# V products in column halves, six gather slots, and the attention pairs written out in place of a loop

## The chip, the cores and the metric

One core of a Trainium2 chip runs the whole program in one launch. The metric is the device time of the launch in microseconds. Three runs of the kernel before gave 2260.9, 2261.88 and 2269.76 us; their median, 2261.88 us, is the time to compare with.

## The reference, cut to what matters

The input is `(4, 1024, 128)` in fp32: 4 sequences, 4096 tokens, 128 features. Six residual stages follow each other, each on a layer norm of the running sum:

```python
x = x + 0.5 * L0_ffn(layernorm(x))     # quantised 128x128 linear
x = x + L0_attn(layernorm(x))          # 16 heads of 8, all 1024 keys
x = x + 0.5 * L0_ffn(layernorm(x))
x = x + 0.5 * L1_ffn(layernorm(x))     # mixture of 8 experts, 128 -> 512 -> 128
x = x + L1_attn(layernorm(x))
x = x + 0.5 * L1_ffn(layernorm(x))
```

In the mixture each expert takes the 256 tokens of a sequence that score highest for it, so there are 4 x 8 = 32 units (sequence, expert) of 256 tokens, and each result is added back to its token's row with its weight.

## The kernel before, in words

The engines each have one instruction stream, written by hand, and meet at semaphores. The change touches the two attention stages and the two mixture stages.

**Attention.** Heads are taken two at a time: 32 pairs for each stage (`PAIRS`). A pair has 16 units (`UNITS_A`), a unit being one of the two heads and one block of 128 rows. For each unit:

- TensorE makes the "maximum" scores of 128 queries against 1024 keys (L713, two matmuls of 512 columns) into one of two double banks, 8 units ahead of their use. VectorE reduces them to a negated row maximum (L1098, 128x1024) and so frees the double bank (`a_free`). GpSimd and a TensorE transpose (L737, at unit `TURN` = 11) turn a pair's maxima into rows that go into the query operand.
- TensorE makes the "key" scores (L719, two matmuls of 512 columns, keys on the partitions) into a ring of three banks, and ScalarE takes the exponential of each (L601) and frees the bank (`c_free`). Maximum scores use one half of the array's rows, key scores the other, so that the two can run side by side. In the stream they alternate: maximum, key, maximum, key. These four are called a fill below.
- In every even unit TensorE multiplies the exponentials of the key tile `LAG` = 2 behind with V (L727): four fp32 matmuls of 512 columns in four column groups of the array, which show as eight instructions, into bank 7 (`AV_BANK`). These are called a V block below. After a pair's last V block, which stands in unit 2 of the next pair, ScalarE copies bank 7 out (L576, its unit 3) and TensorE waits for that copy at unit 4.

The pairs are the steps `step(it, s)` with pair `4 * it + s`. Pairs 0 to 3 and 28 to 31 are written out. Pairs 4 to 27 are six passes of a hardware loop (`Fori(1, PAIRS // 4 - 1)`) on SyncE, ScalarE, TensorE and VectorE, so there are five jumps back in each attention stage. GpSimd's pairs are written out already.

**Mixture.** Unit `v` goes through: gather of its rows from DRAM by GpSimd (L301, two indirect DMAs into slot `v % 4` of `xg`), transpose on TensorE (L894), copy by VectorE (L1252), first product (L905), Gelu on ScalarE (L630), second product (L916), weighting by VectorE into slot `v % 4` of `yg` (L1261), and two indirect DMAs of GpSimd that add the rows to the running sum in DRAM (L306). GpSimd's own order sets the rhythm: four gathers first, then for each `v` a wait for `y_ready`, the adds of `v`, and the gather of `v + 4`. TensorE's order is

```python
for w in range(-2, UNITS):
    turn_rows(w + 2)     # waits for the gathered rows of w + 2
    hidden(w + 1)
    back(w)
```

so the rows of `w + 2` must have landed before TensorE gets to the second product of `w`.

Of the kernel before, what the change touches and what calls it, by code (L numbers as in the profile page):

```python
# [12 lines left out]
def build(nc, x_in, attn0_w, attn0_wo, ffn_w, attn1_w, attn1_wo, bias_cols, gate_w, w1, w2, bias_rows, out, upto=6):  # L13
    fp32, bf16, fp16, i32 = mybir.dt.float32, mybir.dt.bfloat16, mybir.dt.float16, mybir.dt.int32
    ALU, ACT, AX = mybir.AluOpType, mybir.ActivationFunctionType, mybir.AxisListType.X

    P = 128
    B, N, D = x_in.shape
    T = B * N // P
    TB = N // P  # L20
    H, DH = 16, D // 16
    HALF = N // 2
    PAIRS = B * H // 2
# [5 lines left out]
    CT = CAP // P  # L29
# [15 lines left out]
    with ctx:  # L45
# [50 lines left out]
        def bank(k, n=1):  # L96
            return PS[:, 512 * k:512 * (k + n)]
# [42 lines left out]
        hid = R5[:, 0:2 * FT * CAP].rearrange("p (r f c) -> p r f c", r=2, f=FT)  # L140
        o = 2 * FT * CAP
        ROW = D + E
        xg = R5[:, o:o + 4 * CT * ROW].rearrange("p (r c d) -> p r c d", r=4, c=CT)
        o += 4 * CT * ROW
        xgT = R5[:, o:o + 2 * CAP].rearrange("p (r c) -> p r c", r=2)
        o += 2 * CAP
        yg = R5[:, o:o + 4 * CT * D].rearrange("p (r c d) -> p r c d", r=4, c=CT)
# [21 lines left out]
        if len(AT) < 2:  # L169
# [1 line left out]
        ME = [sems(f"moe{n}", "ready", "t_full", "t_free", "cmp", "count",  # L171
                   "thr")
              for n in range(upto > 3 and 1 + (upto > 5))]
        U = sems("unit", "x_full", "x_ready", "h_full", "h_ready", "y_full", "y_ready", w_in=2, rows_in=4, added=B, x_back=B)
        UNITS = B * E
        STAGES = [("ffn", 0), ("attn", 0), ("ffn", 1), ("moe", 0), ("attn", 1), ("moe", 1)][:upto]

# [18 lines left out]
        def exps_of(kt, i):  # L196

            return pexp[kt % 4 // 2][:, 2 * (kt % 2) + i, :]
# [33 lines left out]
        def _(pool):  # L232
# [31 lines left out]
            for kind, n in STAGES:  # L264
# [26 lines left out]
                if kind == "moe":  # L291
                    S = ME[n]
                    total = sums_of(n)

                    def column(v, c):
                        b, e = unit(v)
                        return bass.IndirectOffsetOnAxis(ap=index[:, e % 4, b, e // 4, c:c + 1], axis=0)

                    def gather(v):
                        for c in range(CT):  # L300
                            nc.gpsimd.indirect_dma_start(out=xg[:, v % 4, c, :], out_offset=None, in_=hd[:, :],  # L301
                                                         in_offset=column(v, c)).then_inc(U["rows_in"][v % 4], 16)

                    def add(v):
                        for c in range(CT):
                            nc.gpsimd.indirect_dma_start(out=total, out_offset=column(v, c), in_=yg[:, v % 4, c, :],  # L306
                                                         in_offset=None, compute_op=ALU.add
                                                         ).then_inc(U["added"][unit(v)[0]], 16)

                    pool.wait_ge(G["rows_out"], 16 * B * (n + 1))  # L310
                    pool.wait_ge(G["probs"], 16 * (n + 1))
                    pool.wait_ge(G["index"], n + 1)
                    for v in range(4):
                        gather(v)
                    pool.wait_ge(G["x_out"], 16 * (n + 1))
                    for v in range(UNITS):
                        b, e = unit(v)
                        pool.wait_ge(U["y_ready"], n * UNITS + v + 1)
                        if e:
                            pool.wait_ge(U["added"][b], 16 * CT * (n * E + e))  # L320
                        add(v)
                        if v + 4 < UNITS:
                            gather(v + 4)
                if kind != "attn":
                    continue
                for c in range(T // 4):
# [28 lines left out]
        def _(sp):  # L355
# [11 lines left out]
            def attention(a, k):  # L367
# [63 lines left out]
                        stack(s + 1)  # L431
                sp.wait_ge(S["parts_out"], WRITES * (B - 1))
                sp.wait_ge(S["v_free"], T // 4)
                with sp.Fori(1, PAIRS // 4 - 1) as it:
                    for s in range(4):
                        step(it, s)

# [61 lines left out]
        def _(act):  # L499
# [32 lines left out]
            def attention(a, k):  # L532
# [72 lines left out]
                turned(0, 0, None, -1)  # L605
                for s in range(4):
                    step(0, s, first=True)
                with act.Fori(1, PAIRS // 4 - 1) as it:
                    for s in range(4):
                        step(it, s)  # L610
                for s in range(4):
# [31 lines left out]
        def _(pe):  # L643
# [38 lines left out]
            def attention(a, k):  # L682
# [37 lines left out]
                                     QL[rows_of, slot, h * HALF:(h + 1) * HALF], start=True, stop=True  # L720
                                     ).then_inc(S["c_full"], 1)

                def with_v(s, kt):

                    for j in range(4):
                        i, h = j // 2, j % 2
                        last = nc.tensor.matmul(  # L727
                            bank(AV_BANK)[32 * j:32 * j + 16, :],
                            VL[:, s, (kt * 2 + i) * 16:(kt * 2 + i) * 16 + 16],
                            exps_of(kt, i)[:, h * HALF:(h + 1) * HALF],  # L730
                            start=kt == 0, stop=kt == TB - 1, tile_position=(0, 32 * j))
                    last.then_inc(S["av_done"], 1)

                def turn_maximum(q, c):

# [4 lines left out]
                def step(it, s, first=False, pairs_ahead=2, has_t=True):  # L740


                    p = 4 * it + s
                    pe.wait_ge(S["m_in"][s], 32 * (it + 1))
                    for u in range(UNITS_A):
                        kt = u // 2
                        ahead = (u + AHEAD) // UNITS_A + 1
                        has_a = ahead <= pairs_ahead
                        if u == UNITS_A - AHEAD and has_a:
                            pe.wait_ge(S["load"][(s + 2) % 4], LOAD * (it + 1 + (s + 2) // 4))  # L750
                        if u == TURN and has_t:
                            pe.wait_ge(S["c_free"], place(p, TURNED) - 2)
                            turn_maximum(p + 1, TURNED)
                        for h in range(2):
                            if has_a:
                                if h == 0:
                                    pe.wait_ge(S["a_free"], UNITS_A * (p + 1) + AHEAD + u - 1)
                                ins = maximum_scores((s + ahead) % 4, (u + AHEAD) % UNITS_A, h)
                                if h == 1:
                                    ins.then_inc(S["a_full"], 1)  # L760
                            c = fill_of(u, h, has_t)
                            if not (first and s == 0 and c < 2):
                                pe.wait_ge(S["c_free"], place(p, c) - 2)
                            key_scores(s, u, h, c)
                        if u % 2 == 0:
                            if kt >= LAG:
                                if kt == LAG and not (first and s == 0):
                                    pe.wait_ge(S["u_evac"], p)
                                pe.wait_ge(S["c_free"], place(p, fill_of(2 * (kt - LAG) + 1, 1, has_t)) + 1)
                                with_v(s, kt - LAG)  # L770
                            elif not (first and s == 0):
                                pe.wait_ge(S["c_free"], place(p - 1, fill_of(2 * (kt + TB - LAG) + 1, 1)) + 1)
                                with_v((s + 3) % 4, kt + TB - LAG)


                for n in range(UNITS_A + AHEAD):
# [8 lines left out]
                    maximum_scores(q, u, 1).then_inc(S["a_full"], 1)  # L785
                for s in range(4):
                    step(0, s, first=True)
                with pe.Fori(1, PAIRS // 4 - 1) as it:
                    for s in range(4):
                        step(it, s)  # L790
                last = PAIRS // 4 - 1
# [18 lines left out]
            def moe(n, k):  # L810
# [76 lines left out]
                pe.wait_ge(G["index"], n + 1)  # L887

                def turn_rows(v):
                    pe.wait_ge(U["rows_in"][v % 4], 16 * CT * ((n * UNITS + v) // 4 + 1))  # L890
                    if v >= 2:
                        pe.wait_ge(U["x_ready"], n * UNITS + v - 1)
                    for c in range(CT):
                        last = nc.tensor.transpose(bank(2 + v % 2)[:, c * P:(c + 1) * P], xg[:, v % 4, c, 0:D], idf[:])  # L894
                    last.then_inc(U["x_full"], 1)

                def hidden(v):
# [41 lines left out]
        def _(dve):  # L939
# [117 lines left out]
            def attention(a, k):  # L1057
# [52 lines left out]
                    maximum(n, n // UNITS_A, n % UNITS_A)  # L1110
                for s in range(4):
                    step(0, s)
                with dve.Fori(1, PAIRS // 4 - 1) as it:
                    for s in range(4):
                        step(it, s)
                for s in range(2):
# [23 lines left out]
            def moe(n, k):  # L1140
# [113 lines left out]
                def weighted(v):  # L1254
                    b, e = unit(v)
                    dve.wait_ge(U["y_full"], n * UNITS + v + 1)
                    if v >= 4:
                        was, of = unit(v - 4)
                        dve.wait_ge(U["added"][was], 16 * CT * (n * E + of + 1))
                    for c in range(CT):  # L1260
                        ins = nc.vector.tensor_scalar(yg[:, v % 4, c, :], bank(v % 2)[:, c * D:(c + 1) * D],  # L1261
                                                      xg[:, v % 4, c, D + e:D + e + 1], 0.5, ALU.mult, ALU.mult)
                    ins.then_inc(U["y_ready"], 1)

                for w in range(-2, UNITS):
# [56 lines left out]
```

## Time and profile before

| | |
|---|---|
| runs | 2260.9, 2261.88, 2269.76 us (median 2261.88) |
| the profiled execution | 2273.79 us, span of the trace 2272.1 us |
| first attention stage, from its score matmuls | about 131 to 796 us |
| first mixture, from its first gather | 967 to 1213 us |
| second attention stage | about 1258 to 1915 us |
| second mixture, from its first gather | 2024 to 2272 us |
| DVE busy | 1710.4 us (75%) |
| PE busy | 1817.8 us (80%) |
| ACT busy | 1282.9 us (56%) |
| POOL busy | 457.6 us (20%) |

PE is TensorE's matmuls, PEld its weight loads, DVE VectorE, ACT ScalarE, POOL GpSimd. A matmul's end in the trace is modelled, so that a matmul is shown longer than the time after which the next can start, and PE shown busy is not PE at its peak; starts are the sounder figures. An engine's idle time stands in brackets behind a group, with what released it. Where the engine named there had long been done, it was something else.

### The profile page before, as it was taken

Reading aid. Unit: us, or ns where it says so; the run is one execution under the profiler, and the core shown is the slowest. Engines: PE = TensorE matmul, PEld = TensorE weight load, DVE = VectorE, ACT = ScalarE, POOL = GpSimd, SP = SyncE. Lnnn points to the kernel's source line nnn. Section 1 sums busy time; section 2 is a strip of 40 time slices with the busy share of each in tenths; the row PEclk is TensorE's granted clock in tenths of the full one; section 3 lists DMA queues with packets and bytes.
Section 4 is the critical chain, followed back from the end, with each engine's and each line's share of the span. In section 5 each row is a group of like instructions: output and inputs, shape, how many; then the busy total and the mean of one; then the engine's idle time right before and its main releaser. Section 6 shows DMA issues by size and latency. Waiting matters only on the chain.

```text
span 2272.1 us, 37757 instructions
## 1 busy us (share of the span) xinstructions
PE 1817.8 (80%) x11985; PEld 703.1 (31%) x11985; DVE 1710.4 (75%) x2339; ACT 1282.9 (56%) x2442; POOL 457.6 (20%) x567
## 2 busy tenths in 40 slices
PE   3679999999999857356666799999999999436665
PEld 1411222222222134255654112222222213335555
DVE  8899999999999996811117999999999998751111
ACT  2438888888888822011114388888888886101111
POOL 5110000000000020066763000000000000016766
PEclk9769999999999955578878699999999999567788
DMA  1025101111111103034343151111111111303433
GB/s 48 24 70 199 38 31 33 34 36 36 35 34 45 45 21 92 4 63 74 65 92 88 49 188 37 36 35 35 35 34 34 31 60 45 95 21 65 74 73 51
DMA packets 127016, 125.22 MB, mean 55 GB/s; under 512 B 21811, under 2 KB 87987, under 8 KB 126902
## 3 DMA queue, kind: packets, MB, share of 16 engines
q1 hardware_dynamic: 104374, 106.55, 15.1%
q0 software_dynamic: 22528, 17.32, 5.7%
q8 instruction: 51, 0.84, 0.2%
q14 instruction: 63, 0.52, 0.1%
HBM read 64.06 MB, written 50.59 MB: 50 GB/s over the span
## 4 chain that ended last, share of the span: by engine, by line
PE 41%; DVE 24%; issue 16%; POOL 12%; ACT 4%; DMA 2%; DVEq 0%; ACTq 0%; POOLq 0%
PE ps L727 14%; PE ps L713 13%; DVE mx L1098 13%; PE ps L719 5%; POOL out_dram L306 4%; POOL row_sums L306 4%; POOL r L301 4%; ACT r L601 3%; DVE hn L989 2%; PE ps L837 1%; PE ps L905 1%; PE ps L678 1%; PE ps L676 1%; DMA r<-token_rows,r 1%; PE ps L805 1%
## 5 line engine op out<-in xcount | busy, mean ns | idle before, releaser
L1098 DVE TENSOR_REDUCE mx<-ps 128x1 f32<-128x1024 f32 x1024 | 1206.8, 1220 | 52.2 <-PE ps L713 41.9
L601 ACT ACTIVATE r<-ps 128x512 f32<-128x512 f32 x2048 | 1058.6, 603 | 146.5 <-PE ps L719 143.6
L719 PE MATMUL ps<-ql,kl 51*128 51x512 bf16 x2048 | 676.5, 386 | 23.0 <-ACT r L601 17.8
L713 PE MATMUL ps<-kl,ql 48*128 48x512 bf16 x2048 | 624.9, 395 | 46.9 <-DVE ps L1093 13.2
L727 PE MATMUL ps<-r 128*16 128x512 f32 x4096 | 540.9, 600 | 0.0
L630 ACT ACTIVATE r<-ps 128x1024 f32<-128x1024 f32 x64 | 65.6, 1024 | 533.1 <-PE ps L905 533.1
L713 PEld LDWEIGHTS ps<-kl,ql 48*128 48x128 bf16 x2048 | 142.1, 94 | 675.6 <-DVE mx L1098 637.4
L345 POOL CAST mp<-mx 128x16 bf16<-128x16 f32 x64 | 13.6, 212 | 1194.5 <-DVE mx L1098 1194.5
L1261 DVE TENSOR_SCALAR r<-ps,r 128x128 f32<-128x128 f32 x128 | 39.0, 346 | 240.9 <-PE ps L916 240.9
L719 PEld LDWEIGHTS ps<-ql,kl 51*128 51x128 bf16 x2048 | 151.7, 93 | 210.8 <-ACT r L601 207.0
L301 POOL DMA_INDIRECT r<-token_rows,r x128 | 127.1, 993 | 280.7 <-DVE r L1244 242.2
L905 PE MATMUL ps<-r 128*128 128x256 f32 x512 | 168.1, 488 | 0.0
L894 PE MATMUL ps<-idf,r 128*128 128x128 f32 x128 | 35.1, 366 | 164.1 <-DMA r<-token_rows,r 164.1
L1252 DVE COPY r<-ps 128x256 f32<-128x256 f32 x64 | 27.1, 423 | 169.9 <-PE ps L894 169.8
L916 PEld LDWEIGHTS ps<-r 128*128 128x128 f32 x1024 | 135.6, 206 | 5.6
L653 PE MATMUL ps<-idf,hn 128*128 128x128 f32 x193 | 42.1, 366 | 115.4 <-POOL hn L289 61.8
L916 PE MATMUL ps<-r 128*128 128x128 f32 x1024 | 133.1, 287 | 0.0
L905 PEld LDWEIGHTS ps<-r 128*128 128x128 f32 x512 | 124.7, 256 | 21.2
L306 POOL DMA_INDIRECT out_dram<-r x64 | 102.1, 1596 | 58.2 <-DVE r L1261 35.5
L306 POOL DMA_INDIRECT row_sums<-r x64 | 102.2, 1597 | 57.8 <-DVE r L1261 43.2
L727 PEld LDWEIGHTS ps<-r 128*16 128x16 f32 x4096 | 67.0, 94 | 119.1 <-issue 114.5
L837 PE MATMUL ps<-r,ones 128*128 128x32 bf16 x736 | 32.8, 190 | 58.6 <-DVE r L1187 54.5
(138 smaller groups left out, 1133.1 us busy)
## 6 DMA issues: line engine op xcount, KB each, us to landing
r<-in_w_dram SPq DMA_DIRECT2D x64, 256.0 KB, 3.2
ql<-q_parts SPq DMA_DIRECT2D x128, 96.0 KB
kl<-k_parts SPq DMA_DIRECT2D x128, 96.0 KB
r<-r SPq DMA_DIRECT2D x64, 128.0 KB
contexts<-r SPq DMA_DIRECT2D x256, 32.0 KB
r<-contexts SPq DMA_DIRECT2D x32, 256.0 KB, 3.3
q_parts<-r SPq DMA_DIRECT2D x8, 768.0 KB, 3.5
k_parts<-r SPq DMA_DIRECT2D x8, 768.0 KB, 5.6
```

What stands on the lines that cost most here:

```text
L301: nc.gpsimd.indirect_dma_start(out=xg[:, v % 4, c, :], out_offset=None, in_=hd[:, :], in_offset=column(v, c)).then_inc(U["rows_in"][v % 4] ...
L306: nc.gpsimd.indirect_dma_start(out=total, out_offset=column(v, c), in_=yg[:, v % 4, c, :], in_offset=None, compute_op=ALU.add).then_inc(U[ ...
L601: nc.scalar.activation(exps_of(kt, i)[:, h * HALF:(h + 1) * HALF], ring_bank(c), ACT.Exp).then_inc(S["c_free"], 1)
L630: nc.scalar.activation(hid[:, v % 2, :, :].rearrange("p f c -> p (f c)"), bank(4 + 2 * (v % 2), 2), ACT.Gelu).then_inc(U["h_ready"], 1)
L713: return nc.tensor.matmul(bank(2 * (u % 2) + h), QL[rows_of, slot, qt * P:(qt + 1) * P], KL[rows_of, slot, h * HALF:(h + 1) * HALF], start ...
L719: nc.tensor.matmul(ring_bank(c), KL[rows_of, slot, kt * P:(kt + 1) * P], QL[rows_of, slot, h * HALF:(h + 1) * HALF], start=True, stop=True ...
L727: last = nc.tensor.matmul(bank(AV_BANK)[32 * j:32 * j + 16, :], VL[:, s, (kt * 2 + i) * 16:(kt * 2 + i) * 16 + 16], exps_of(kt, i)[:, h * ...
L837: last = nc.tensor.matmul(dst.rearrange("p (b e) -> p b e", b=B), ones[:], by_tile(flags, j), start=j == 0, stop=j == TB - 1)
L905: last = nc.tensor.matmul(bank(4 + 2 * r, 2)[:, f * CAP:(f + 1) * CAP], w1b[:, w % 2, f * P:(f + 1) * P], xgT[:, r, :], start=True, stop=True)
L916: last = nc.tensor.matmul(bank(r)[:, c * D:(c + 1) * D], hid[:, r, f, c * P:(c + 1) * P], w2b[:, w % 2, f, :], start=f == 0, stop=f == FT - 1)
L989: last = nc.vector.tensor_scalar(Hn[:, t, :], src[:, t, :], MEAN[:, t:t + 1], SCALE[:, t:t + 1], ALU.subtract, ALU.mult)
L1098: nc.vector.tensor_reduce(mx[:, par, i * TB + qt:i * TB + qt + 1], bank(2 * (u % 2), 2), AX, ALU.max, negate=True).then_inc(S["a_free"], 1)
```

## The change

The edits in words:

1. `with_v` takes `parts`, halves of 256 of a column group's 512 columns. A V block's first half is issued in the even unit and its second in the odd unit after it. The pair's last key tile is not spread: both its halves stand in unit 2 of the next pair, as 16 instructions. `av_done` is still counted once for each key tile, at the second half.
2. The gather buffer `xg` has six slots instead of four. GpSimd issues six units' gathers first, and the gather of `v + 6` behind the adds of `v`. The waits for landed rows are counted by slot, over both mixtures.
3. The four loops over the middle pairs become Python loops: the 24 pairs are written out on SyncE, ScalarE, TensorE and VectorE.

```diff
-        xg = R5[:, o:o + 4 * CT * ROW].rearrange("p (r c d) -> p r c d", r=4, c=CT)
-        o += 4 * CT * ROW
+        GATHERS = 6
+        xg = R5[:, o:o + GATHERS * CT * ROW].rearrange("p (r c d) -> p r c d", r=GATHERS, c=CT)
+        o += GATHERS * CT * ROW
...
-                    for v in range(4):
+                    for v in range(GATHERS):
                         gather(v)
                     pool.wait_ge(G["x_out"], 16 * (n + 1))
                     for v in range(UNITS):
...
                         add(v)
-                        if v + 4 < UNITS:
-                            gather(v + 4)
+                        if v + GATHERS < UNITS:
+                            gather(v + GATHERS)
...
-                with act.Fori(1, PAIRS // 4 - 1) as it:
+                for it in range(1, PAIRS // 4 - 1):
                     for s in range(4):
                         step(it, s)
...
-                def with_v(s, kt):
-
-                    for j in range(4):
-                        i, h = j // 2, j % 2
-                        last = nc.tensor.matmul(
-                            bank(AV_BANK)[32 * j:32 * j + 16, :],
-                            VL[:, s, (kt * 2 + i) * 16:(kt * 2 + i) * 16 + 16],
-                            exps_of(kt, i)[:, h * HALF:(h + 1) * HALF],
-                            start=kt == 0, stop=kt == TB - 1, tile_position=(0, 32 * j))
-                    last.then_inc(S["av_done"], 1)
+                def with_v(s, kt, parts=(0, 1)):
+
+                    for part in parts:
+                        at = slice(part * HALF // 2, (part + 1) * HALF // 2)
+                        for j in range(4):
+                            i, h = j // 2, j % 2
+                            last = nc.tensor.matmul(
+                                bank(AV_BANK)[32 * j:32 * j + 16, at],
+                                VL[:, s, (kt * 2 + i) * 16:(kt * 2 + i) * 16 + 16],
+                                exps_of(kt, i)[:, h * HALF:(h + 1) * HALF][:, at],
+                                start=kt == 0 and part == 0, stop=kt == TB - 1 and part == 1,
+                                tile_position=(0, 32 * j), skip_group_check=True)
+                    if 1 in parts:
+                        last.then_inc(S["av_done"], 1)
...
-                        if u % 2 == 0:
-                            if kt >= LAG:
-                                if kt == LAG and not (first and s == 0):
-                                    pe.wait_ge(S["u_evac"], p)
+                        if kt >= LAG:
+                            if u == 2 * LAG and not (first and s == 0):
+                                pe.wait_ge(S["u_evac"], p)
+                            if u % 2 == 0:
                                 pe.wait_ge(S["c_free"], place(p, fill_of(2 * (kt - LAG) + 1, 1, has_t)) + 1)
-                                with_v(s, kt - LAG)
-                            elif not (first and s == 0):
+                            with_v(s, kt - LAG, (u % 2,))
+                        elif not (first and s == 0) and u < 2 * LAG - 1:
+                            if u % 2 == 0:
                                 pe.wait_ge(S["c_free"], place(p - 1, fill_of(2 * (kt + TB - LAG) + 1, 1)) + 1)
-                                with_v((s + 3) % 4, kt + TB - LAG)
+                            with_v((s + 3) % 4, kt + TB - LAG, (0, 1) if u == 2 * LAG - 2 else (u % 2,))
```

## Rows read from the trace of the kernel before

**Rows 1.** Stretches: length; PE, PEld, DVE, ACT, POOL busy (count); clock, DMA share, GB/s.

```profile
128.00:796.00 668.00, 634.03 (x4140) 136.59 (x4140) 636.83 (x544) 555.78 (x1090) 28.82 (x129) 0.97 0.15 50
967.00:1213.00 246.00, 155.56 (x832) 136.87 (x832) 36.36 (x116) 34.15 (x34) 165.80 (x128) 0.81 0.40 72
```

**Rows 2.** L1098's idle time before it (us, times), 160 to 790, then 1280 to 1910.

```profile
  PE ps L713: 23.6, 71
...
  PE ps L713: 15.7, 62
```

**Rows 3.** VectorE in order of time: start, length, what, count, idle before.

```profile
166.64 7.12 DVE L1098 TENSOR_REDUCE mx<-ps 128x1 f32<-128x1024 f32 x6 [1.00 <-PE ps L713]
173.96 11.89 DVE L1098 TENSOR_REDUCE mx<-ps 128x1 f32<-128x1024 f32 x10 [0.19 <-PE ps L713]
...
283.41 7.13 DVE L1098 TENSOR_REDUCE mx<-ps 128x1 f32<-128x1024 f32 x6 [0.22 <-PE ps L713]
...
302.92 7.12 DVE L1098 TENSOR_REDUCE mx<-ps 128x1 f32<-128x1024 f32 x6 [0.30 <-PE ps L713]
...
319.57 1.23 DVE L1098 TENSOR_REDUCE mx<-ps 128x1 f32<-128x1024 f32 x1 [0.95 <-PE ps L713]
...
324.21 7.12 DVE L1098 TENSOR_REDUCE mx<-ps 128x1 f32<-128x1024 f32 x6 [0.31 <-PE ps L713]
...
1294.45 2.35 DVE L1098 TENSOR_REDUCE mx<-ps 128x1 f32<-128x1024 f32 x2 [1.57 <-PE ps L713]
```

**Rows 4.** ScalarE at one jump back of its loop, first attention stage.

```profile
317.97 3.04 ACT L601 ACTIVATE r<-ps 128x512 f32<-128x512 f32 x6 [2.09 <-PE ps L719]
```

**Rows 5.** Instruction transfers of one queue, 240 to 720 us, then 1360 to 1840 us.

```profile
q14 instruction: 31, 0.25, 0.2%
...
q14 instruction: 5, 0.04, 0.0%
```

**Rows 6.** TensorE's matmuls: end of a fill, a V block, start of a fill.

```profile
673.04 0.39 PE L719 MATMUL ps<-ql,kl 51*128 51x512 bf16 x1
673.35 1.05 PE L727 MATMUL ps<-r 128*16 128x512 f32 x8
674.34 0.39 PE L713 MATMUL ps<-kl,ql 48*128 48x512 bf16 x1
674.57 0.38 PE L713 MATMUL ps<-kl,ql 48*128 48x512 bf16 x1
```

**Rows 7.** TensorE in the first mixture, one unit after long idle, one after short.

```profile
990.93 0.69 PE L894 MATMUL ps<-idf,r 128*128 128x128 f32 x2 [5.38 <-DMA r<-token_rows,r]
991.41 3.62 PE L905 MATMUL ps<-r 128*128 128x256 f32 x8
994.83 2.15 PE L916 MATMUL ps<-r 128*128 128x128 f32 x16
...
997.86 1.89 PE L905 MATMUL ps<-r 128*128 128x256 f32 x8
999.58 1.95 PE L916 MATMUL ps<-r 128*128 128x128 f32 x16
```

**Rows 8.** GpSimd in the mixtures: last early gather, units 0, 2 and 3, last adds.

```profile
976.22 0.95 POOL L301 DMA_INDIRECT r<-token_rows,r  x1 [0.30 <-issue]
983.26 1.63 POOL L306 DMA_INDIRECT row_sums<-r  x1 [6.09 <-DVE r L1261]
...
997.90 1.62 POOL L306 DMA_INDIRECT row_sums<-r  x1 [2.11 <-DVE r L1261]
1004.32 1.63 POOL L306 DMA_INDIRECT row_sums<-r  x1 [0.30 <-issue]
...
1208.48 1.56 POOL L306 DMA_INDIRECT row_sums<-r  x1 [0.30 <-issue]
...
2041.50 1.62 POOL L306 DMA_INDIRECT out_dram<-r  x1 [8.10 <-issue]
...
2265.05 1.55 POOL L306 DMA_INDIRECT out_dram<-r  x1 [0.30 <-issue]
```

More of the change, by code:

```diff
@@ L173, in build @@
               for n in range(upto > 3 and 1 + (upto > 5))]
-        U = sems("unit", "x_full", "x_ready", "h_full", "h_ready", "y_full", "y_ready", w_in=2, rows_in=4, added=B, x_back=B)
+        U = sems("unit", "x_full", "x_ready", "h_full", "h_ready", "y_full", "y_ready", w_in=2, rows_in=6, added=B, x_back=B)
         UNITS = B * E
@@ L300, in gather @@
                         for c in range(CT):
-                            nc.gpsimd.indirect_dma_start(out=xg[:, v % 4, c, :], out_offset=None, in_=hd[:, :],
-                                                         in_offset=column(v, c)).then_inc(U["rows_in"][v % 4], 16)
+                            nc.gpsimd.indirect_dma_start(out=xg[:, (n * UNITS + v) % GATHERS, c, :], out_offset=None, in_=hd[:, :],
+                                                         in_offset=column(v, c)).then_inc(U["rows_in"][(n * UNITS + v) % GATHERS], 16)
                     def add(v):
@@ L433, in attention @@
                 sp.wait_ge(S["v_free"], T // 4)
-                with sp.Fori(1, PAIRS // 4 - 1) as it:
+                for it in range(1, PAIRS // 4 - 1):
                     for s in range(4):
@@ L607, in attention @@
                     step(0, s, first=True)
-                with act.Fori(1, PAIRS // 4 - 1) as it:
+                for it in range(1, PAIRS // 4 - 1):
                     for s in range(4):
@@ L787, in attention @@
                     step(0, s, first=True)
-                with pe.Fori(1, PAIRS // 4 - 1) as it:
+                for it in range(1, PAIRS // 4 - 1):
                     for s in range(4):
@@ L889, in turn_rows @@
                 def turn_rows(v):
-                    pe.wait_ge(U["rows_in"][v % 4], 16 * CT * ((n * UNITS + v) // 4 + 1))
+                    g, r = divmod(n * UNITS + v, GATHERS)
+                    pe.wait_ge(U["rows_in"][r], 16 * CT * (g + 1))
                     if v >= 2:
@@ L893, in turn_rows @@
                     for c in range(CT):
-                        last = nc.tensor.transpose(bank(2 + v % 2)[:, c * P:(c + 1) * P], xg[:, v % 4, c, 0:D], idf[:])
+                        last = nc.tensor.transpose(bank(2 + v % 2)[:, c * P:(c + 1) * P], xg[:, r, c, 0:D], idf[:])
                     last.then_inc(U["x_full"], 1)
@@ L1112, in attention @@
                     step(0, s)
-                with dve.Fori(1, PAIRS // 4 - 1) as it:
+                for it in range(1, PAIRS // 4 - 1):
                     for s in range(4):
@@ L1261, in weighted @@
                         ins = nc.vector.tensor_scalar(yg[:, v % 4, c, :], bank(v % 2)[:, c * D:(c + 1) * D],
-                                                      xg[:, v % 4, c, D + e:D + e + 1], 0.5, ALU.mult, ALU.mult)
+                                                      xg[:, (n * UNITS + v) % GATHERS, c, D + e:D + e + 1], 0.5, ALU.mult, ALU.mult)
                     ins.then_inc(U["y_ready"], 1)
```

## The prediction

> **What bounds the kernel now.** I read the busy time by stretch first, then for each of the two kinds of stage the line that is densest there, then the order of time around its idle gaps.
>
> In attention it is VectorE: 636.8 of 668 us busy, with TensorE at 634.0 and ScalarE at 555.8 [rows 1]. TensorE's figure rests on modelled ends, so the question is which of the two waits for the other. The reductions stand back to back with a gap of 0.19 us, then 0.22 to 0.30 us, in each pair, and all gaps wait for the maximum scores, L713: 23.6 us in the first stage, 15.7 us in the second [rows 2]. The order of time shows ten reductions in 11.89 us, 1.19 us each, and a pair in 302.92 - 283.41 = 19.51 us, sixteen of which are 19.0 of work [rows 3]. So VectorE's floor is 19.0 us a pair, and all that this change can win in attention is 23.6 + 15.7 = 39.3 us.
>
> Why the small gaps: a V block holds TensorE for 674.34 - 673.35 = 0.99 us, in every second unit [rows 6]. VectorE frees a double bank every 1.19 us. The fill behind a V block starts late and is done just when VectorE asks for it, so anything that adds 0.2 us (the copy of bank 7, the turned maxima) comes out as a gap.
>
> The first stage has larger gaps every fourth pair, the first of them 0.95 us, and that stretch takes 324.21 - 302.92 = 21.29 us against 19.51 [rows 3], 1.8 us more. They sit at the loop's jumps back, of which there are five. ScalarE stands idle for 2.09 us there, named as waiting for key scores that had been made [rows 4]. In that stage one instruction queue moves 31 packets over the loop, in the second stage 5 [rows 5], and the second stage has no such gaps (15.7 us over 62 gaps) [rows 2]. So the first stage's loop fetches its code again at each jump. The Trainium skill (Runtime: NRT & Kernel Launch, section Instruction fetch mechanics) says that a taken branch to code outside the two-page window stalls until it is fetched; the trace agrees for one of its two loops.
>
> In the mixtures no engine is full: GpSimd 165.8 of 246 us [rows 1]. GpSimd and TensorE wait for each other in a ring: the adds of v wait for the second product of v, that one stands behind the transpose of v + 2 in TensorE's order, which waits 5.38 us for its rows [rows 7], and these are gathered only behind the adds of v - 2. GpSimd waits 2.11 us at the adds of v = 2 and 0.30 us at the next [rows 8], and similar waits recur through the stage. Without a wait a unit costs GpSimd 1004.32 - 997.90 = 6.42 us (two adds, two gathers, 0.3 between all).
>
> **Part 1, six gather slots.** The rows of w + 2 are then requested behind the adds of w - 4, two units or 12.8 us earlier. The wait for rows is 5.38 us where it is long [rows 7], so GpSimd should never wait again after its first add. The four added early gathers take 4 x 1.25 = 5.0 us and lie in the 6.09 us in which GpSimd waits for the first result [rows 8]; the first add stays where it is. From there: 26 units with a gather at 6.42 and six without at 2 x (1.56 + 0.30) = 3.72, 166.9 + 22.3 = 189.2 us. Now it is 1208.48 + 1.56 - 983.26 = 226.8 and 2265.05 + 1.55 - 2041.50 = 225.1 [rows 8]. Gain 37.6 + 35.9 = 73.5 us. TensorE must then do a unit in 6.42 us: at full clock at most 0.5 (transpose) + 1.7 + 1.95, about 4.2 us; after long idle 0.5 + 3.4 + 2.15, about 6.1 [rows 7]. Both fit, with the clock back at 2.4 GHz by the second product (2.15 against 1.95). The lower bound of the part is 0, should the gathers only queue longer.
>
> **Part 2, the jumps.** Five of 1.8 us in the first stage, none in the second: 9 us. Code in line costs nothing that I can see: pairs 0 to 3 are in line today, and they too show only the small gaps (0.19 us before ten reductions) [rows 3]. Code is needed faster (each pair's V instructions double), still about one or two 16 KB pieces in 19 us. Bounds: 0 and 9.3.
>
> **Part 3, halved V blocks.** A half block is eight instructions of 256 columns, and no row has it in four column groups. Going by the mixture's fp32 matmuls, eight of 256 columns take 1.89 us (0.236 each) and sixteen of 128 take 1.95 (0.122 each) [rows 7], so 128 columns are 0.114 and 512 are 0.456 us. A whole V block of two rounds is 0.91 of columns and 0.08 of everything else. A half is 0.46 + 0.08 = 0.54 us; I take 0.55. Getting into a block costs 673.35 - 673.04 = 0.31 less the 0.23 of the matmul before: 0.08, say 0.09 [rows 6]. A fill is 0.46 when it waits for nothing. So TensorE has 16 x 0.46 + 8 x 1.08 = 16.0 us a pair now, and 16 x 0.46 + 14 x 0.64 + 1.16 (the unsplit one, 0.08 longer) = 17.5 after, against VectorE's 19.0. In each ordinary unit it is 1.10 us against 1.19, and the next fill can start nearly when the bank is free, with half a microsecond in hand where it had 0.04. That swallows the turned maxima and the late ScalarE after the bank's copy. What stays late is the fill of unit 3, behind the unsplit block of unit 2: about 0.1 us a pair.
>
> The small gaps are 39.3 - 9 (jumps) - 1.00 - 1.57 (the stages' starts) [rows 3] = 27.7 us, 0.43 a pair. Less 64 x 0.1 left, the gain is 21 us. Bounds: a gain of 27.7; at the other end a half that costs as much as a whole, 0.99: 7.36 + 14 x 1.08 + 1.16 = 23.6 us a pair, 4.2 more than today's 19.5, a loss of 267 us. The columns are really halved and the two shapes above say that columns are what an fp32 matmul costs, so I stand near the low end. A key tile's `av_done` now comes one unit later, which ScalarE waits for only three units on; the pair's last one, on which the V slots' loads and the copy of bank 7 hang, stays in unit 2.
>
> A rule of the Trainium skill speaks against this part (TensorEngine Tiling (Array Packing), sections Key Properties and Instruction Overhead): changing the tiling mode drains the array, and a matmul has about 60 cycles of overhead. The blocks per pair go from 8 to 15, each with a change in and out, and 64 fp32 instructions are added. By that page an estimate at 2.4 GHz is 64 x 0.025 = 1.6 us a pair before drains, where the rows give 1.5 in all; with drains it would take most of the 1.5 us left under VectorE's floor, and the gain of this part would shrink towards nothing.
>
> **Sum.** 73.5 + 9 + 21 = 103.5 us. The profiled execution took 2273.8 us (span 2272.1), 0.5% over the median of the runs, in stages alike, so the sum is taken off the median: 2261.9 - 103.5 = 2158 us.
>
> **Rivals.**
>
> - *Attention stays where it is* (0.14). The halves fill TensorE's stream so that gaps come back elsewhere; only the jumps and the mixtures count: 2262 - 73.5 - 9 = 2180, or 2189 if the jumps' time is lost too. For it: 17.5 of 19.0 us leaves little, and ScalarE's ring is three banks deep. Against: a fill's wait is 0.5 us from mattering.
> - *The mixtures give half* (0.12). The gathers are early, but another wait takes over: the adds' landing, the four `yg` slots, or expert weights that are asked for only behind a second product. 2262 - 37 - 30 = 2195. For it: DMA is already 40% busy [rows 1]. Against: each of these has two or more units of time.
> - *TensorE becomes the bound of attention* (0.06): the slower side. Mechanism: the drains between 64-row and 32-column groups. A pair takes today's 19.5 us when a half costs (19.5 - 7.36 - 1.16 - 14 x 0.09) / 14 = 0.69 us. The kernel as a whole is slower only when attention loses more than the 82.5 us of the other parts: 1.3 us more a pair, 0.79 us a half. At 0.99 it would be 2262 + 267 - 82.5 = 2446.
> - *TensorE's clock stays at 1.2 GHz in the mixtures* (0.02), as gaps come in every unit: 0.5 + 3.4 + 3.6 = 7.5 us a unit, over 6.42 and over today's 7.0; 2262 + 64 x 0.5 - 30 = 2264. Against: after 5.38 us idle it was back by the second product [rows 7].
> - *Nothing to see* (0.01): gains and losses cancel.
>
> **How the numbers follow.** The forecast has 0.65 (2145 to 2172 by itself): its floor is all gaps and all waits gone, 2262 - 39 - 74 = 2149, with the spread of runs beneath. The range reaches over the first two rivals: 2145 to 2197, leaving out the slower cases and some of each. A measurement tells 0.5%, 11 us, from no change. Faster 0.91; within 0.5% 0.03 (the clock rival and the cancelling one); slower 0.06.
>
> **What the profile after would show.** L1098's idle sum near 9 us over both stages, pairs of 19.1 us, no gap above 0.5 us every fourth pair. L727 in x8 groups of 256 columns, each fill 0.55 us behind its block's start. GpSimd's units at 6.42 us with only "issue" gaps, the stage 37 us shorter, TensorE's wait for rows about 0.4 to 2.2 us in each unit rather than 0.6 and 5. The prediction is wrong if a half block exceeds 0.69 us, if GpSimd still waits for L1261, or if code in line brings gaps of its own at every 16 KB.

## The result, and the profile after

The kernel after takes 2098.57 us (median of four runs, 2091.56 to 2102.38) against 2262.96 us (four runs, 2260.9 to 2269.76): a ratio of 0.9265, 95% interval 0.9234 to 0.9297. It is 164 us faster, and 59 us faster than the 2158 us that was forecast, below the range of 2145 to 2197. The sign and the two mixtures were as forecast; the two attention stages gave 88 us where 30 were forecast.

The profiled execution has a span of 2089.8 us. First the two stretches that answer to [rows 1], with the same columns.

```profile
128.00:800.00 672.00, 637.81 (x6290) 164.46 (x6289) 666.89 (x633) 584.54 (x1119) 40.25 (x135) 0.94 0.15 51
902.00:1107.00 205.00, 140.73 (x832) 125.85 (x832) 35.51 (x112) 34.15 (x34) 164.93 (x128) 0.88 0.46 84
```

The first is longer than the attention stage now and holds some of what follows; VectorE is busy in all of it but 5 us. The mixture has GpSimd's 165 us of work in 205 us instead of 246.

L1098 is L1105 now. Its idle time over both attention stages, which [rows 2] had at 23.6 and 15.7 us, and VectorE in order of time through the first stage:

```profile
L1105 DVE TENSOR_REDUCE mx<-ps x1024: 1208/1211/1226, 126.0 to 1739.3; 128x1 f32<-128x1024 f32 x171
  PE ps L714: 5.4, 6
```

```profile
161.01 1.23 DVE L1105 TENSOR_REDUCE mx<-ps 128x1 f32<-128x1024 f32 x1 [0.72 <-PE ps L714]
162.84 547.40 DVE L1105 TENSOR_REDUCE mx<-ps 128x1 f32<-128x1024 f32 x482 [0.61 <-PE ps L714]
```

The last line is the surprise. It has no gap over 482 reductions, as forecast, but they take 547.40 us, 1.136 us each. Before, ten of them in a row without a shown gap took 11.89 us, 1.19 each [rows 3], and the prediction took that for VectorE's own speed. The single starts tell more. In the kernel before, three neighbours inside a group that the trace shows as gapless:

```profile
302.92 2.35 DVE L1098 TENSOR_REDUCE mx<-ps 128x1 f32<-128x1024 f32 x2 [0.30 <-PE ps L713]
...
305.30 1.23 DVE L1098 TENSOR_REDUCE mx<-ps 128x1 f32<-128x1024 f32 x1
```

```profile
304.06 2.47 DVE L1098 TENSOR_REDUCE mx<-ps 128x1 f32<-128x1024 f32 x2
```

They start at 302.92, 304.06 and 305.30: 1.14 us apart, then 1.24. And in the kernel after, at 299.18, 300.31 and 301.44:

```profile
299.18 1.21 DVE L1105 TENSOR_REDUCE mx<-ps 128x1 f32<-128x1024 f32 x1
300.31 1.21 DVE L1105 TENSOR_REDUCE mx<-ps 128x1 f32<-128x1024 f32 x1
301.44 2.34 DVE L1105 TENSOR_REDUCE mx<-ps 128x1 f32<-128x1024 f32 x2
```

Each reduction is recorded with 1.21 to 1.23 us, but the next can start 1.13 us after it. So a start that is 0.1 us late leaves no idle time in the trace: the recorded length covers it. The distances between starts, read from the trace as medians over the pairs 1 to 28 of the first stage, by the unit whose fill is reduced:

```
us          even  odd    unit 3  unit 5  unit 11  a pair
before      1.141 1.243  1.242   1.516   1.406    19.51
after       1.131 1.131  1.185   1.131   1.131    18.16
```

(After, unit 4 has 1.142.) Before, every odd unit was 0.1 us late, on top of the two gaps a pair that could be seen. The even units' 1.141 is no lateness of their fills: the second maximum matmul of the fill at 672.62 starts at 672.85 and its reduction at 673.73, 0.88 us later, where 0.41 us is the least in these traces. In all the traces 1.141 or 1.142 us is the distance after a reduction that itself began late. TensorE's order answers to [rows 6]:

```profile
399.94 0.63 PE L730 MATMUL ps<-r 128*16 128x256 f32 x8
400.50 0.39 PE L714 MATMUL ps<-kl,ql 48*128 48x512 bf16 x1
400.73 0.38 PE L714 MATMUL ps<-kl,ql 48*128 48x512 bf16 x1
401.04 0.62 PE L730 MATMUL ps<-r 128*16 128x256 f32 x8
401.60 0.39 PE L714 MATMUL ps<-kl,ql 48*128 48x512 bf16 x1
```

A half block lasts 0.56 us to the next fill (0.55 forecast), a fill with its half block 1.10 us (1.10 forecast). TensorE has 0.03 us a unit to spare.

GpSimd in the mixtures, which answers to [rows 8]: the last early gather, the first adds and their successors, then the last adds of each mixture.

```profile
916.43 0.95 POOL L302 DMA_INDIRECT r<-token_rows,r  x1 [0.30 <-issue]
918.62 1.63 POOL L307 DMA_INDIRECT row_sums<-r  x1 [1.24 <-DVE r L1268]
...
944.27 1.62 POOL L307 DMA_INDIRECT row_sums<-r  x1 [0.30 <-issue]
...
950.67 1.62 POOL L307 DMA_INDIRECT row_sums<-r  x1 [0.30 <-issue]
...
1105.84 1.55 POOL L307 DMA_INDIRECT row_sums<-r  x1 [0.30 <-issue]
...
1895.51 1.62 POOL L307 DMA_INDIRECT out_dram<-r  x1 [0.50 <-issue]
...
2082.80 1.56 POOL L307 DMA_INDIRECT out_dram<-r  x1 [0.30 <-issue]
```

A unit takes 6.40 us, the adds 1107.39 - 918.62 = 188.8 and 188.9 us (189.2 forecast). The first add waits 1.24 us where it waited 6.09: the four added gathers filled that time and did not move it.

Where the time went, from first to last start in each kernel's trace, in us:

```
                                 before  after  saved  forecast
first attention, reductions       631.1  583.0   48.1  } 30 together
second attention, reductions      622.9  583.4   39.5  }
first mixture, adds               225.2  187.2   38.0  37.6
second mixture, adds              223.6  187.3   36.3  35.9
all else                                         20.4  0
```

The four staged parts give 161.9 us, near the 164 us of the medians. Of the other 20.4 us, 16.7 lie in two linear stretches on which the change has no part, and these differ from trace to trace: over these two traces and those of the experiments the stretch up to the first reduction took 124.2 to 131.4 us and the one from the first attention's last reduction to the first gather 192.1 to 208.5, whatever the kernel. The second goes with TensorE's granted clock: a mean share of 0.66 to 0.68 of full speed in the six traces with 192 to 195 us, 0.58 to 0.64 in the eight with 198 to 209. In the first the clock does not sort the traces, and its cause stays open. The trace after is of the fastest of the four runs.

### The profile page after: what moved, and what is told of

Its sections match the earlier page's. It is cut to its first block, busy times and chain, and to the rows that moved or that the text cites. A ratio compares the mean times of both kernels' runs of the same rounds, so it can differ in the third digit from the quotient of the medians.

```text
span 2089.8 us, 40273 instructions
## 1 busy us (share of the span) xinstructions
PE 1720.5 (82%) x16081; PEld 690.8 (33%) x16081; DVE 1668.2 (80%) x2339; ACT 1316.4 (63%) x2442; POOL 456.7 (22%) x567
## 4 chain that ended last, share of the span: by engine, by line
DVE 64%; POOL 14%; PE 13%; issue 7%; DMA 1%; ACT 0%; POOLq 0%; DVEq 0%
DVE mx L1105 53%; POOL out_dram L307 5%; POOL row_sums L307 4%; POOL r L302 4%; PE ps L730 3%; DVE hn L996 2%; PE ps L843 2%; PE ps L714 1%; PE ps L720 1%; PE ps L679 1%; PE ps L677 1%; DMA row_sums<-r 1%; PE ps L811 1%; DVE bn L963 1%; DVE r L1242 1%
## 5 line engine op out<-in xcount | busy, mean ns | idle before, releaser
L1105 DVE TENSOR_REDUCE mx<-ps 128x1 f32<-128x1024 f32 x1024 | 1165.6, 1212 | 5.8 <-PE ps L714 5.4
L602 ACT ACTIVATE r<-ps 128x512 f32<-128x512 f32 x2048 | 1098.5, 596 | 28.2 <-PE ps L720 13.7
L714 PE MATMUL ps<-kl,ql 48*128 48x512 bf16 x2048 | 640.0, 395 | 30.0 <-DVE ps L1100 13.2
L720 PE MATMUL ps<-ql,kl 51*128 51x512 bf16 x2048 | 638.2, 385 | 1.4 <-ACT r L602 1.3
L730 PE MATMUL ps<-r 128*16 128x256 f32 x8192 | 629.0, 385 | 0.0
L730 PEld LDWEIGHTS ps<-r 128*16 128x16 f32 x8192 | 141.4, 94 | 390.9 <-ACT r L602 189.0
L714 PEld LDWEIGHTS ps<-kl,ql 48*128 48x128 bf16 x2048 | 114.0, 94 | 471.5 <-DVE mx L1105 394.7
L1268 DVE TENSOR_SCALAR r<-ps,r 128x128 f32<-128x128 f32 x128 | 39.0, 346 | 215.8 <-PE ps L923 215.8
L720 PEld LDWEIGHTS ps<-ql,kl 51*128 51x128 bf16 x2048 | 127.3, 94 | 60.8 <-ACT r L602 59.6
L912 PE MATMUL ps<-r 128*128 128x256 f32 x512 | 142.0, 428 | 0.0
L923 PEld LDWEIGHTS ps<-r 128*128 128x128 f32 x1024 | 135.3, 206 | 4.7
L912 PEld LDWEIGHTS ps<-r 128*128 128x128 f32 x512 | 105.7, 217 | 14.5
L307 POOL DMA_INDIRECT row_sums<-r x64 | 102.0, 1594 | 20.4 <-issue 18.3
```

The lines of the kernel that those rows point to most:

```text
L602: nc.scalar.activation(exps_of(kt, i)[:, h * HALF:(h + 1) * HALF], ring_bank(c), ACT.Exp).then_inc(S["c_free"], 1)
L714: return nc.tensor.matmul(bank(2 * (u % 2) + h), QL[rows_of, slot, qt * P:(qt + 1) * P], KL[rows_of, slot, h * HALF:(h + 1) * HALF], start ...
L720: nc.tensor.matmul(ring_bank(c), KL[rows_of, slot, kt * P:(kt + 1) * P], QL[rows_of, slot, h * HALF:(h + 1) * HALF], start=True, stop=True ...
L730: last = nc.tensor.matmul(bank(AV_BANK)[32 * j:32 * j + 16, at], VL[:, s, (kt * 2 + i) * 16:(kt * 2 + i) * 16 + 16], exps_of(kt, i)[:, h * ...
L912: last = nc.tensor.matmul(bank(4 + 2 * r, 2)[:, f * CAP:(f + 1) * CAP], w1b[:, w % 2, f * P:(f + 1) * P], xgT[:, r, :], start=True, stop=True)
L923: last = nc.tensor.matmul(bank(r)[:, c * D:(c + 1) * D], hid[:, r, f, c * P:(c + 1) * P], w2b[:, w % 2, f, :], start=f == 0, stop=f == FT - 1)
```

## The experiments

All are against the kernel before on the same chip. Theory A, formed on seeing the trace after: the V block's length closes a ring between TensorE and VectorE, and halving it lets VectorE run at its real floor. (The runs bear out that the block's length closes a ring; the rows under the dose show that its partner is ScalarE.) Theory B: code in line is what made VectorE faster.

**e1, halves alone.**

```diff
-                                with_v(s, kt - LAG)
+                            with_v(s, kt - LAG, (u % 2,))
```

(with the rest of edit 1, and nothing of the other two)

> The kernel before with the halved V blocks alone (loops and four gather slots stay). Theory A (the V block's length closes a ring TensorE-VectorE: release, fill, V block, fill, reduction, 2.38 us for two units against 2.26 of VectorE): a pair takes 18.2 us instead of 19.5 in both stages, the jumps back of the first stage stay (9 us), so about 79 us are saved: 2184 us, ratio 0.965. Theory B (code in line, without waits on register values, is what made VectorE faster): at most the 28 us of small gaps are saved, 2235 us or more.

2231.76 us (2227.72 to 2232.44), ratio 0.9833 [0.9805, 0.9861]: 37 us, not 79. By the time alone theory B would look the better; the trace says otherwise. The ordinary units do run at 1.131 us, pairs at 18.3 us. But the jumps now cost 3 to 8 us each, in both stages. VectorE at one:

```profile
298.90 4.62 DVE L1103 TENSOR_REDUCE mx<-ps 128x1 f32<-128x1024 f32 x4
306.17 1.22 DVE L1103 TENSOR_REDUCE mx<-ps 128x1 f32<-128x1024 f32 x1 [2.65 <-PE ps L713]
307.77 1.23 DVE L1103 TENSOR_REDUCE mx<-ps 128x1 f32<-128x1024 f32 x1 [0.37 <-PE ps L713]
```

and the queue of the 16 KB instruction pieces, in 240 to 700 us, first before, then here:

```profile
q8 instruction: 5, 0.08, 0.1%
```

```profile
q8 instruction: 52, 0.85, 0.8%
```

A part that pays in line pays half as much in a loop. That called for g1.

**e2, pairs written out alone.**

```diff
-                with pe.Fori(1, PAIRS // 4 - 1) as it:
+                for it in range(1, PAIRS // 4 - 1):
```

(and the same on the other three engines)

> The kernel before with the 24 middle pairs written out and nothing else. Theory A: only the five jumps of the first stage go, 9 us, about 2254 us, ratio 0.996; alternate reductions still start 1.14 and 1.24 us after the one before. Theory B: 60 us or more are saved, under 2205 us.

2254.59 us (2246.55 to 2261.49), ratio 0.9941 [0.9915, 0.9967], 14 us by the medians and 7 to 19 by the interval, against 9 expected. The first stage's reductions take 621.0 us (10.1 saved), the second's 621.4 (1.5 saved); odd units still start 1.243 us after even ones. Its idle time in the first stage, to set against [rows 2]:

```profile
L1098 DVE TENSOR_REDUCE mx<-ps x485: 1211/1216/1226, 159.6 to 748.9; 128x1 f32<-128x1024 f32 x162
  PE ps L713: 14.0, 61
```

Theory B is out: code in line does not make VectorE faster.

**e3, six gather slots alone.**

```diff
-                        if v + 4 < UNITS:
-                            gather(v + 4)
+                        if v + GATHERS < UNITS:
+                            gather(v + GATHERS)
```

> The kernel before with six gather slots alone. The prediction's part 1: GpSimd never waits after its first add, 189 us from first add to last in both mixtures instead of 226 and 225, about 74 us saved: 2189 us, ratio 0.967. If the clock of TensorE or the landing of the adds took over, half of that, 2226 us.

2193.73 us (2191.39 to 2199.39), ratio 0.9674 [0.9643, 0.9705]: 75 us. The adds span 187.1 us in each mixture:

```profile
L307 POOL DMA_INDIRECT row_sums<-r x64: 1553/1582/1633, 981.9 to 1169.1; - x64
L307 POOL DMA_INDIRECT out_dram<-r x64: 1557/1584/1629, 1998.9 to 2186.0; - x64
```

**e4, both halves in the even unit.** All else as after. Theory C: the shorter matmuls help wherever they stand.

```diff
-                            with_v(s, kt - LAG, (u % 2,))
+                                with_v(s, kt - LAG)
```

> The kernel after with both halves of every key tile issued in the even unit: the same matmuls, not spread. Theory A: the block is 0.08 us longer than the old whole one and stands in the ring again, so a pair takes about 20.1 us instead of 18.16, 124 us in all: about 2222 us, ratio to before 0.98. Theory C (the shorter matmuls themselves are what helps, wherever they stand): within 20 us of the kernel after, about 2100.

2176.53 us (2168.98 to 2191.92), ratio 0.9606 [0.9554, 0.9659]: 78 us slower than after. Odd units are back at 1.249 us, pairs at 19.47. Theory C is out: it is the spreading that helps. The size was missed by over a third (124 us expected), since the block of sixteen is no longer than the old one of eight:

```profile
400.29 1.06 PE L730 MATMUL ps<-r 128*16 128x256 f32 x16
401.27 0.39 PE L714 MATMUL ps<-kl,ql 48*128 48x512 bf16 x1
```

0.98 us from start to start, against 0.99 [rows 6].

**f1, f2, f3, the dose.** Kernel after, with whole blocks in even units, and columns left out of key tiles 1 to 7 (480, 448 and 256 are multiplied).

```diff
-                            bank(AV_BANK)[32 * j:32 * j + 16, :],
+                            bank(AV_BANK)[32 * j:32 * j + 16, 0:(HALF if kt == 0 else 480)],
-                            exps_of(kt, i)[:, h * HALF:(h + 1) * HALF],
+                            exps_of(kt, i)[:, h * HALF:h * HALF + (HALF if kt == 0 else 480)],
```

> The kernel after with whole V blocks in the even units, as before, and the last 32 of the 512 columns left out of key tiles 1 to 7 (their part of the product is missing). Theory A: 32 columns are 0.057 us over two rounds, and the ring of two units shortens by that: every second reduction starts 1.186 us after the one before instead of 1.243, and a pair takes about 19.05 us instead of 19.43. If TensorE's ring were not what sets the rhythm, nothing would change.

> The same with 64 columns left out, 0.114 us of block. Theory A: the ring falls to 2.27 us for two units, just over VectorE's 2.262: every second reduction at about 1.14 us, a pair about 18.6 us with the two small gaps left.

> The same with 256 columns left out: blocks as long as the halves of the kernel after, but only in the even units. Theory A: VectorE's floor of 1.131 us in every unit, a pair 18.1 to 18.2 us; going from 448 to 256 columns gains only the small gaps.

Single runs of 2140.25, 2130.07 and 2111.12 us. From the traces, in us:

```
columns   odd units   unit 5  unit 11   a pair   forecast
512 (e2)  1.243       1.435   1.407     19.43
480       1.190       1.435   1.353     19.06    19.05
448       1.135-1.140 1.434   1.298     18.69    18.6
256       1.131       1.238   1.131     18.22    18.1 to 18.2
```

The first 32 columns take 0.053 us out of every odd unit, the next 32 about as much, and then it is within 0.01 us of VectorE's 1.131; from there it is mainly the two larger gaps that are left to win. So the V block stands in the ring of two units with its full length.

That does not fit a ring through VectorE. Its way goes from the late reduction at 672.59 to the next one at 673.73, that one's end, the fill at 675.00, the V block at 675.74, the fill behind it at 676.72 and the next late reduction at 677.36: 4.77 us, which are four units, with one V block in them. By that, 32 columns could have taken 0.027 us out of two units. And the fill at 675.00 lasts 0.74 us only because it is held up itself. What holds it, in the kernel before:

```profile
674.34 0.39 PE L719 MATMUL ps<-ql,kl 51*128 51x512 bf16 x1
674.77 0.60 ACT L601 ACTIVATE r<-ps 128x512 f32<-128x512 f32 x1 [0.32 <-PE ps L719]
675.42 0.09 PEld L719 LDWEIGHTS ps<-ql,kl 51*128 51x128 bf16 x1 [0.23 <-ACT r L601]
675.74 1.05 PE L727 MATMUL ps<-r 128*16 128x512 f32 x8
676.73 0.39 PE L719 MATMUL ps<-ql,kl 51*128 51x512 bf16 x1
```

The ring is the one of the three key banks, between TensorE and ScalarE. ScalarE reads the first key score behind a V block from 674.77 to 675.37. Only then is its bank free for the key score three further on, which is the second of the next fill (675.42); behind that stand the V block (675.74) and the next first key score (676.73). This is 0.43 + 0.65 + 0.32 + 0.99 = 2.39 us, two units with one V block. In the traces of the kernel before, e2, e4 and f1, this second key score starts 0.055 us after the end of that exponential in every even unit (0.056 in some; medians over pairs 5 to 27), so it always waits for ScalarE. In e2 the fills of units 0 and 8 start 0.15 us after the end of the reduction that frees their bank, and not 0.06, so they do not wait for VectorE, and the odd units behind them are late by the same 0.1 us. In the kernel after, one half of the block stands between the first key score and the one that waits, so it runs beside ScalarE's exponential: that key score starts 0.29 us after the exponential's end in most units, and VectorE sets the pace. This is read from traces; no run changed the number of key banks alone.

**f4, five slots.**

```diff
-        GATHERS = 6
+        GATHERS = 5
```

> The kernel after with five gather slots. The rows of w + 2 are asked for behind the adds of w - 3, some 15.4 us before the adds of w are due, and from there to the weighted result it takes about 11: GpSimd still never waits, adds within 187 to 190 us in both mixtures, and the time is that of the kernel after. If more than two units of lead were needed, its waits for L1268 come back.

2110.0 us in one run. The adds span 193.9 and 190.2 us from first to last start: most of the gain, but not within the 187 to 190 expected. In the first mixture it still waits for L1268 near the end, where GpSimd has only adds and takes 3.7 us a unit, so that a lead counted in units is worth less time:

```profile
1112.21 1.56 POOL L307 DMA_INDIRECT row_sums<-r  x1 [4.00 <-DVE r L1268]
```

**g1, TensorE's loop back, and g2, the other three loops back.**

```diff
-                for it in range(1, PAIRS // 4 - 1):
+                with pe.Fori(1, PAIRS // 4 - 1) as it:
```

> The kernel after with TensorE's middle pairs in a loop again; the other engines' pairs stay written out. Theory D (with halved blocks TensorE's loop body no longer stays in its instruction store and is fetched again at each jump): the queue of its 16 KB pieces shows some 50 packets over each stage's loop, four to five microseconds are lost at each of five jumps in both stages, 45 to 57 us in all: about 2150 us, ratio to before 0.948. Rival E (the loss of the halves with loops came from ScalarE's or SyncE's loops): within 10 us of the kernel after.

> The kernel after with the loops back on SyncE, ScalarE and VectorE, TensorE written out. Theory D: only the first stage's jumps cost, about 10 us as before the change: about 2109 us, ratio 0.93. Rival E: 45 us or more, 2145 us.

g1: 2164.62 us (2161.06 to 2165.56), ratio 0.9544 [0.9519, 0.957], 66 us over the kernel after. g2: 2112.95 us (2104.22 to 2121.81), ratio 0.9324 [0.9287, 0.936], 15 us over. g1 moves 52 of the 16 KB pieces in 240 to 700 us, as e1 does. A jump in g1:

```profile
289.29 18.31 DVE L1105 TENSOR_REDUCE mx<-ps 128x1 f32<-128x1024 f32 x16
310.96 1.22 DVE L1105 TENSOR_REDUCE mx<-ps 128x1 f32<-128x1024 f32 x1 [3.36 <-PE ps L714]
313.07 1.22 DVE L1105 TENSOR_REDUCE mx<-ps 128x1 f32<-128x1024 f32 x1 [0.89 <-PE ps L714]
```

```profile
309.89 0.10 PEld L714 LDWEIGHTS ps<-kl,ql 48*128 48x128 bf16 x1 [3.69 <-issue]
```

Theory D, that TensorE's loop body, made longer by the halves, is fetched again at each jump, holds: g1 has the loss and g2 has not, and at the jump TensorE stands idle for 3.69 us and waits for nothing that the trace shows. Before the change the shorter body moved 5 pieces in the same stretch, and the second stage's jumps cost nothing. It is not the fetching as such that costs: the kernel after, with no loop, moves 38 pieces there and e2 25, without a gap. That leaves the jump. The Trainium skill's rule that a taken branch breaks the fetching ahead (Runtime: NRT & Kernel Launch, section Instruction fetch mechanics) agrees with g1 and e1. Its window of two pages does not fit TensorE's loop before: by e2's 25 pieces in some 24 pairs, four pairs are about four pieces, an estimate, and they were not fetched again. Around a jump, two neighbouring pairs take 5.5 to 7.4 us more than two others. The size is 9 us over the upper end of what was expected. In both kernels unit 3 is later too (1.251 and 1.288 us).

**g3, thirds, and g4, the kernel after again.**

```diff
+                            if u == 0:
+                                with_v((s + 3) % 4, TB - 2, (0, 344))
+                            elif u == 1:
+                                with_v((s + 3) % 4, TB - 2, (344, HALF))
+                                with_v((s + 3) % 4, TB - 1, (0, 168))
+                            else:
+                                with_v((s + 3) % 4, TB - 1, (168, HALF))
```

> The kernel after with the last two key tiles of a pair spread evenly over units 0, 1 and 2 of the next pair (344 columns, then 168 and 168, then 344) in place of 256, 256 and 512. Theory A: unit 3's fill is on time, its reduction 1.131 us after the one before instead of 1.185, and a pair takes 18.10 us instead of 18.16: 4 us or 0.2% under the kernel after. Rival: the added change of columns in unit 1 costs more than it saves, and the late reduction moves to unit 2.

> The kernel after, unchanged, beside the other three: its median as before, 2092 to 2102 us, attention 583 us from first to last reduction in each stage, adds 187 us in each mixture. The spread between its runs should come from the linear stages, where TensorE's clock rises earlier or later, and not from these four.

g3: 2093.6 us (2091.34 to 2096.97), 0.9237 [0.9216, 0.9258]. g4: 2098.28 us (2090.82 to 2100.66), 0.9251 [0.9227, 0.9276]. The intervals overlap, and the traces say that g3 has won nothing: a pair takes 18.18 us against 18.17, with unit 3 at 1.205 us and not 1.131. So the unsplit block alone does not make unit 3 late. In the kernel after, the fills of units 0 to 3 start 0.15, 0.11, 0.07 and 0.47 us after the end of the reduction that frees their bank; in g3 it is 0.16, 0.27, 0.37 and 0.48. TensorE has the same work up to unit 3 however it is spread, and arrives there as late. g4 repeats its attention (582.8 and 583.6 us) and its adds (187.1 and 187.2) within 0.3 us of the first trace, while its stretch up to the first reduction took 128.5 us against 126.0.

## Why the prediction was wrong, point by point

- *Six gather slots, 73.5 us*: right. 74.3 in the traces, 75 in e3. The rivals on the clock and on half a gain are out.
- *The jumps, 9 us*: right. 11.6 in e2's traces, and in g2's 15.2, of which about 8 sit at the first stage's jumps and the rest in a later unit 3. But it was priced in the kernel before alone. With the halves in it TensorE's loop would cost another 66 us (g1), so writing the pairs out is what lets the halves pay in full. The prediction saw only that code is needed faster and added the parts as if they were independent.
- *The cost of a half block*: right in what counts. 0.56 us against 0.55, a unit 1.10 against 1.10. Its split was wrong: the sum had 0.08 us for the instructions and 0.09 for getting in; e4 shows that eight more instructions cost nothing and that a second block costs 2 x 0.56 - 0.99 = 0.13 us. Of the Trainium skill's two rules (TensorEngine Tiling (Array Packing), Key Properties and Instruction Overhead) the drain at a change of mode goes with this 0.13 us, though no run parts it from other costs of a second block. The 60 cycles for each matmul, added up as the prediction did, would have given e4 0.2 us a block, and there is none. The section also says that one column takes as long as 60, and read so, as a least time, the rule leaves matmuls of 256 columns alone.
- *"So VectorE's floor is 19.0 us a pair, and all that this change can win in attention is 23.6 + 15.7 = 39.3 us"*: this is the step that failed. The floor is 16 x 1.131 = 18.1 us. With e2 as the base the halves win 38.0 us in each stage, 76 instead of 21, and these 55 us are nearly the whole miss of 59. The 11.89 us for ten reductions were a mean of 1.141 and 1.243.
- The working had the evidence. It found that the fill behind a V block "is done just when VectorE asks for it" with 0.04 us in hand. Such a coincidence in every second unit, in two stages, is the mark of a ring. Two more rows of the kernel before show it, a fill's start and the late reduction:

```profile
672.62 0.39 PE L713 MATMUL ps<-kl,ql 48*128 48x512 bf16 x1
```

```profile
674.98 1.22 DVE L1098 TENSOR_REDUCE mx<-ps 128x1 f32<-128x1024 f32 x1
```

  The reduction starts at 674.98, as soon as the fill begun at 674.34 is done. From the fill at 672.62 to the one at 675.00 it is 2.38 us, just two of the reductions' 1.19. VectorE's period was TensorE's, and TensorE's was the way round through ScalarE and the three key banks (the rows under the dose).
- *The rival that attention stays where it is* had that ring in its sentence, "ScalarE's ring is three banks deep", and was put off with "a fill's wait is 0.5 us from mattering". In the kernel before a key score waited for ScalarE in every even unit already. The halves took that wait away in most units, where the rival had them bring it about.
- *0.1 us a pair left at unit 3*: 0.065 us (1.185 and 1.142 against 1.131), but its cause was only in part the one named (g3).
- *TensorE as the bound of attention*: the threshold of 0.69 us a half was computed against 19.5 us a pair. Against the real floor it is nearer: at 0.56 TensorE has 0.03 us a unit left. (The loss of 267 us at a half of 0.99 is 265 by the sum's own terms.)

## What to carry to other kernels

When two engines hand buffers to each other, take the floor of one from its densest starts, not from the mean over a group without gaps: the recorded length can hide a wait of a tenth of a microsecond. A period that just equals a partner's is likely to be the partner's. To find the ring that sets it, look for the way round on which nothing lies ready and waits, since every way round adds up to the period once its waits are counted; and compare the dose, since a term on the ring counts in full. A longer loop body can turn a free loop into one that is fetched at every jump, so an edit that adds instructions to a loop is to be priced together with the loop. Lead in a ring of buffers is time, not slots: where the units get shorter, at a tail, the same slots give less.

## What the runs showed of the hardware that was not expected

- A 128x1024 fp32 reduction from PSUM is recorded with 1.208 to 1.227 us, and the next starts 1.131 us after it when its operand is ready early, 1.141 us after it where it itself began late.
- Sixteen fp32 matmul instructions of 256 columns in four column groups take 0.98 us, eight of 512 take 0.99. Breaking the block in two with a fill between costs 0.13 us.
- TensorE's loop over four pairs moved 5 pieces of 16 KB with whole V blocks and 52 with halves, over 460 us; each jump then cost 5.5 to 7.4 us. Written out, the same code moved 38 pieces and lost nothing.
- A key score's bank is written again 0.055 us after ScalarE's exponential has read it, where TensorE waits for it.
